# Capacity experts: every token through every expert, or tokens moved to 1280 expert slots by indirect transfers

## The chip, the core and the metric

The kernel runs on one core of a Trainium2 chip. The core has a matrix engine (TensorE, PE in the profile), a vector engine (VectorE, DVE), a scalar engine (ScalarE, ACT), a general engine (GpSimd, POOL) and SyncE (SP), which here only issues transfers. They share an on-chip memory of 128 partitions (SBUF) and a small accumulator memory (PSUM, eight banks of 128 x 512 numbers, the tensor `bank` in the code). The engines run their own programs side by side and meet at semaphores. The metric is the device time of one execution in microseconds. The granted clock is the share of TensorE's full speed that the chip gave it: 0.50 is 1.2 GHz and 1.00 is 2.4 GHz.

## The reference, cut to what matters

Eight layers work on 4096 tokens of 128 numbers, all in fp32. The change touches the sixth only, a mixture of experts with a capacity of 160 tokens for each of eight experts; the ninth expert takes the tokens that found no place.

```
probs = softmax(xf @ router_w + router_b); eid = argmax(probs)      # one expert for each token
rank  = (place of the token among those of its expert, in token order)
valid = rank < 160
buf   = zeros(8, 160, 128); buf[eid, pos] += xf * valid
h     = relu(buf @ w1 + b1)                                         # 128 -> 512, for each expert
y     = h @ w2 + b2                                                 # 512 -> 128
y_tok = y[eid, pos] * valid
yov   = relu(xf @ ow1 + ob1) @ ow2 + ob2                            # the ninth, on all tokens
out   = y_tok + yov * (1 - valid);   x = x + out
```

So at most 1280 of the 4096 tokens get the result of one of the eight experts. `xf` is the layer-normed `x`.

## The kernel before, in words

Tokens stand in `x_resid` (partition = token within a tile of 128, 32 tiles). `NB` = 8 batches of `S` = 512 tokens, `TT` = 4 tiles each. `capacity_experts` (L2720) has three blocks, and the engines meet at a barrier between them:

- `norm_stage(chip, "cn")` (L131) norms the tokens, turns them on TensorE and leaves them, features on partitions, in `xT_all`. With `keep=` it also has POOL copy the normed tokens, unturned, to another tensor (L264); the state-space layer uses that, this one does not.
- The routing block (tag `cr`, L2753 to L2823): 32 small products with the router, softmax and argmax on DVE, two products that count the tokens of each expert, ranks, and `sel`, a row of nine for each token that has a single 1: the expert whose slot it got, or the ninth. TensorE turns `sel` to `selT` (9 x 4096).
- The expert block (tag `cx`, L2844 to L2899): SP loads both weight sets of all nine experts (`w1`, `w2`, 2304 KB each). Then, for every batch, all 512 tokens go through all nine experts: 36 chunks `n`, each a 128x512 product with `w1` (L2867), a Relu on ACT (L2886), a multiplication by the spread selection on DVE (L2898) and a 128x512 product with `w2` (L2876), summed over all 36 chunks in one bank. Once per expert TensorE spreads a row of `selT` over 128 partitions with `pick` (L2864). At the end of the batch `Tail` evacuates the sum (L2915), turns it back (L2924) and adds it to `x_resid` (L2930).

All this is written out by hand: no planner sets the order. TensorE works one chunk ahead of ACT and DVE, with two buffers for each of the intermediates. After the last batch the next layer's norm (`m3n`) begins behind a barrier, so the end of this stage is passed on to the end of the program.

Of the kernel before, what the change touches and what calls it, by code (L numbers as in the profile page):

```python
# [14 lines left out]
P = 128  # L15
D = 128
# [2700 lines left out]
K6 = NE6 + 1  # L2717


def capacity_experts(chip):  # L2720
    nc, dram, bank, ident = chip.nc, chip.dram, chip.bank, chip.ident
    norm_stage(chip, "cn")
    with ExitStack() as outer:
        mo = Scope(chip, "c", outer)
        selT = mo.sb("selT", [K6, NB * S])

        with ExitStack() as ctx:
            m = Scope(chip, "cr", ctx)
# [9 lines left out]
            sel = m.sb("sel", [P, NT, K6])  # L2738
# [8 lines left out]
            sel_ready = m.sem("sel_ready")  # L2747
            turned = m.sem("turned")
            kept = m.sem("kept")
            block = ctx.enter_context(nc.Block())  # L2750
            SH = [P, NT, NE6]

            @block.sync  # L2753
            def _(sp):
                m.start(sp)
                sp.dma_start(rw[:, :], dram["w_c_r"]).then_inc(w_in, 16)
                sp.dma_start(rb[:, :], dram["w_c_rb"].partition_broadcast(P)).then_inc(w_in, 16)
                sp.dma_start(rev[:, :], dram["c_rev"]).then_inc(w_in, 16)
                sp.dma_start(upto[:, :], dram["c_upto"]).then_inc(w_in, 16)

            @block.tensor
            def _(pe):
# [4 lines left out]
                ins.then_inc(made, 1)  # L2767
                pe.wait_ge(oh_ready, AHEAD + 1)
# [3 lines left out]
                pe.wait_ge(sel_ready, AHEAD + 1)  # L2772
                for b in range(NB):
                    if b >= 2:
                        pe.wait_ge(kept, AHEAD + b - 1)
                    for t in range(TT):
                        ins = pe.transpose(bank[0:K6, 3 + b % 2, t * P:(t + 1) * P], sel[:, b * TT + t, :], ident[:, :])
                    ins.then_inc(turned, 1)

            @block.scalar  # L2780
            def _(act):
                act.wait_ge(shifted, AHEAD + 1)
                act.activation(pr[:, :, :], lg[:, :, :], ACT.Exp).then_inc(e_ready, 1)
                for b in range(NB):
                    act.wait_ge(turned, AHEAD + b + 1)
                    act.activation(selT[:, b * S:(b + 1) * S], bank[0:K6, 3 + b % 2, :], ACT.Copy).then_inc(kept, 1)

            @block.vector
            def _(dve):
                dve.wait_ge(w_in, 64)  # L2790
                link = linker(dve, dve_step, 0, 19)
                dve.wait_ge(made, AHEAD + 1)
                link(dve.tensor_tensor(lg[:, :, :], bank[:, 0, 0:NT * NE6].rearrange("p (t e) -> p t e", e=NE6),
                                       rb[:, :].rearrange("p (a e) -> p a e", a=1).to_broadcast(SH), ALU.add))
                link(dve.tensor_reduce(red[:, 0, :], lg[:, :, :], AX.X, ALU.max))
                dve.tensor_tensor(lg[:, :, :], lg[:, :, :],
                                  red[:, 0, :].rearrange("p (t a) -> p t a", a=1).to_broadcast(SH), ALU.subtract)\
                    .then_inc(shifted, 1)
# [3 lines left out]
                link(dve.tensor_tensor(pr[:, :, :], pr[:, :, :],  # L2802
                                       red[:, 1, :].rearrange("p (t a) -> p t a", a=1).to_broadcast(SH), ALU.mult))
# [16 lines left out]
                link(dve.scalar_tensor_tensor(sel[:, :, 0:NE6], rank[:, :, :], float(CAP), oh[:, :, :], ALU.is_le, ALU.mult))  # L2820
# [4 lines left out]
        with ExitStack() as ctx:  # L2825
            m = Scope(chip, "cx", ctx)
            w1 = m.sb("w1", [P, K6 * HC6, P])
            w2 = m.sb("w2", [P, K6 * HC6, D])
            b1 = m.sb("b1", [P, K6 * HC6])
            b2 = m.sb("b2", [K6, D])  # L2830
            pick = m.sb("pick", [K6, K6, P])
            rl = m.sb("rl", [P, 2, S])
            hm = m.sb("hm", [P, 2, S])
            w_in = m.dma_sem("w_in")
            spread = m.sem("spread")
            h_made = m.sem("h_made")
            rl_ready = m.sem("rl_ready")
            hm_ready = m.sem("hm_ready")
            used = m.sem("used")
            tail = Tail(m)  # L2840
            block = ctx.enter_context(nc.Block())
            N = K6 * HC6

            @block.sync  # L2844
            def _(sp):
                m.start(sp)
                sp.dma_start(w1[:, :, :], dram["w_c_1"].rearrange("p (a c) -> p a c", c=P)).then_inc(w_in, 16)
                sp.dma_start(w2[:, :, :], dram["w_c_2"].rearrange("(a p) d -> p a d", p=P)).then_inc(w_in, 16)
                sp.dma_start(b1[:, :], dram["w_c_b1"]).then_inc(w_in, 16)
                sp.dma_start(b2[:, :], dram["w_c_b2"]).then_inc(w_in, 16)  # L2850
                sp.dma_start(pick[:, :, :], dram["c_pick6"].rearrange("k (a c) -> k a c", c=P)).then_inc(w_in, 16)

            @block.tensor
            def _(pe):
                pe.wait_ge(w_in, 80)
                with pe.Fori(0, NB) as b:
                    sT = selT[:, bass.ts(b, S)]
                    for n in range(N + 1):
                        e = n // HC6
                        if n < N:  # L2860
                            if n % HC6 == 0:
                                pe.wait_ge(hm_ready, AHEAD + b * N + max(n - HC6, 0))
                                apart(pe, chip)
                                pe.matmul(bank[:, 4 + e % 2, :], pick[:, e, :], sT, start=True, stop=True).then_inc(spread, 1)  # L2864
                            pe.wait_ge(rl_ready, AHEAD + b * N + max(n - 1, 0))
                            apart(pe, chip)
                            pe.matmul(bank[:, n % 2, :], w1[:, n, :], chip.xT[:, bass.ts(b, S)], start=True, stop=True)\  # L2867
                                .then_inc(h_made, 1)
                        if n == 0:
                            pe.wait_ge(tail.yT_ready, AHEAD + b)  # L2870
                            apart(pe, chip)
                            pe.matmul(bank[:, 7, :], b2[:, :], sT, start=True, stop=False)
                        if n >= 1:
                            pe.wait_ge(hm_ready, AHEAD + b * N + n)
                            apart(pe, chip)
                            pe.matmul(bank[:, 7, :], w2[:, n - 1, :], hm[:, (n - 1) % 2, :], start=False, stop=(n == N))\  # L2876
                                .then_inc(used, 1)
# [421 lines left out]
```

## Time and profile before

| | us |
|---|---|
| median of 3 runs (7955.85 to 7973.55) | 7967.18 |
| the profiled execution | 7966.18 |
| its span, first to last instruction | 7964.4 |
| the norm block `cn`, from its first statistics to its last ACT copy | 5990.06 to 6015.1 |
| routing block, first product to last copy of `selT` | 6019.8 to 6053.2 |
| expert block, first product to last addition | 6072.1 to 6719.9 |
| the next layer's norm begins | 6720.8 |

The mean granted clock is 0.859. Positions are microseconds from the span's start. In the whole program TensorE is busy for 81% of the span, DVE 65%, POOL 43% and ACT 43%. A product of 128x512 in fp32 stands in the trace as two records (576 records for 288 products), so the start of one product and the start of the next say more than the mean of a record. POOL has no busy time between 6012 and 6722.

### The profile page before, as it was taken

How to read it: one execution, taken by the hardware profiler on the slowest of the kernel's cores; microseconds unless marked ns; L12 is line 12 of the kernel's file. 1: busy time of each engine (PE TensorE's matmuls, PEld its weight loads, DVE VectorE, ACT ScalarE, POOL GpSimd, SP SyncE). 2: the span in 40 equal slices, each digit the busy share in tenths (PEclk: the TensorE clock that was granted, in tenths of full speed). 3: DMA queues.
4: the chain of work that ended last, by engine and by line, in shares of the span. 5: the costliest groups of instructions: out<-in, count | busy, mean ns of one | idle time of the engine just before them, and what ended most of it. 6: DMA issues, size and time to landing. Idle time of an engine off the chain costs nothing. (4 is left out here: it accounts for less than half of the span.)

```text
span 7964.4 us, 188310 instructions
## 1 busy us (share of the span) xinstructions
PE 6435.9 (81%) x77572; PEld 3646.7 (46%) x77834; DVE 5195.0 (65%) x7232; ACT 3404.5 (43%) x4465; POOL 3611.4 (45%) x2158
## 2 busy tenths in 40 slices
PE   5886888888888888888888888569786998588768
PEld 2333555555555555555555555322453333233333
DVE  3555777777777777777777776565783333766533
ACT  2333555555555555555555555100452332233212
POOL 2112666666666666667666666210450001233200
PEclk7998999989999899999999998655797999677779
DMA  1000111110111111011111100000000000000000
GB/s 41 1 1 21 33 28 30 40 28 27 35 32 29 29 38 28 27 37 33 28 29 38 28 27 23 1 4 0 12 5 25 0 0 4 1 1 1 1 10 11
DMA packets 94551, 157.47 MB, mean 20 GB/s; under 512 B 26036, under 2 KB 61005, under 8 KB 93031
## 3 DMA queue, kind: packets, MB, share of 16 engines
q1 hardware_dynamic: 93798, 145.68, 6.4%
q8 instruction: 687, 11.26, 0.6%
q14 instruction: 66, 0.53, 0.0%
HBM read 35.80 MB, written 2.10 MB: 5 GB/s over the span
## 5 line engine op out<-in xcount | busy, mean ns | idle before, releaser
L1560 POOL TENSOR_TENSOR l_rn<-l_ssm,minus_half 128x16 f32<-128x16 f32 x384 | 1218.2, 3172 | 188.9 <-DVE l_ssm L1364 183.4
L1354 DVE TENSOR_TENSOR l_t<-l_qk,l_rot 128x1024 f32<-128x1024 f32 x768 | 1139.9, 1524 | 239.5 <-ACT l_qk L1472 232.7
L1142 PE MATMUL bank<-l_wqk,l_xa 128*128 128x512 f32 x1536 | 939.4, 756 | 58.3 <-issue 57.9
L1566 POOL TENSOR_TENSOR l_t<-l_t 128x512 f32<-128x512 f32 x384 | 537.0, 1398 | 522.2 <-DVE l_t L1354 522.2
L1567 POOL TENSOR_TENSOR l_t<-l_t 128x512 f32<-128x512 f32 x384 | 676.2, 1761 | 0.0
L1371 DVE TENSOR_TENSOR l_t<-l_t,l_rn 128x1024 f32<-128x1024 f32 x384 | 623.9, 1625 | 76.2 <-POOL l_rn L1560 76.2
L1575 POOL TENSOR_TENSOR l_pb<-l_pb,l_rr 128x1024 f32<-128x1024 f32 x194 | 451.9, 2329 | 403.7 <-DVE l_rr L1395 389.8
L1142 PEld LDWEIGHTS bank<-l_wqk,l_xa 128*128 128x128 f32 x1536 | 348.3, 241 | 528.7 <-issue 407.2
L1472 ACT ACTIVATE l_qk<-bank 128x512 f32<-128x512 f32 x768 | 449.1, 595 | 319.7 <-PE bank L1142 314.6
L2898 DVE TENSOR_TENSOR cx_hm<-cx_rl,bank 128x512 f32<-128x512 f32 x288 | 198.1, 688 | 447.3 <-ACT cx_rl L2886 447.3
L1379 DVE TENSOR_REDUCE l_mx<-bank 128x8 f32<-128x512 f32 x386 | 248.2, 685 | 365.8 <-PE bank L1163 365.8
L1478 ACT ACTIVATE l_sq<-l_qk 128x1024 f32<-128x1024 f32 x384 | 406.0, 1057 | 137.6 <-DVE l_ss L1359 130.9
L1359 DVE TENSOR_REDUCE l_ss<-l_sq 128x16 f32<-128x1024 f32 x384 | 463.5, 1207 | 0.0
L1149 PE MATMUL bank<-ident,l_t 128*128 128x128 f32 x3088 | 404.8, 274 | 60.8 <-DVE l_t L1371 58.9
L1149 PEld LDWEIGHTS bank<-ident,l_t 128*128 128x128 f32 x3088 | 359.7, 142 | 197.5 <-DVE l_t L1371 99.7
L1529 ACT ACTIVATE l_pb<-l_pb 128x512 f32<-128x512 f32 x386 | 233.1, 628 | 492.0 <-DVE l_pb L1383 491.5
L1177 PE MATMUL bank<-l_pt,l_vb 64*64 64x32 f32 x12416 | 300.9, 230 | 160.2 <-issue 159.0
L1163 PE MATMUL bank<-l_kT,l_qT 64*32 64x64 f32 x24704 | 310.5, 225 | 139.7 <-issue 139.7
L2886 ACT ACTIVATE cx_rl<-bank,cx_b 128x512 f32<-128x512 f32 x288 | 197.9, 687 | 445.7 <-PE bank L2867 445.7
L1237 PE MATMUL bank<-l_wv,l_xa 128*128 128x256 f32 x1536 | 380.5, 391 | 2.6 <-ACT l_qk L1472 1.6
L1163 PEld LDWEIGHTS bank<-l_kT,l_qT 64*32 64x32 f32 x24704 | 263.8, 105 | 236.2 <-issue 236.2
L1184 PE MATMUL bank<-l_ot,l_wo 128*128 128x512 f32 x784 | 363.5, 596 | 2.5 <-ACT l_ot L1538 2.5
(532 smaller groups left out, 12898.4 us busy)
## 6 DMA issues: line engine op xcount, KB each, us to landing
l_vb<-l_va SPq DMA_DIRECT2D x192, 384.0 KB, 3.4
l_vb<-l_va SPq DMA_DIRECT2D x192, 96.0 KB, 3.2
l_wqk<-in_w_l_qk SPq DMA_DIRECT2D x48, 128.0 KB, 2.7
l_xa<-xT_all SPq DMA_DIRECT2D x48, 128.0 KB, 3.2
l_xa<-xT_all SPq DMA_DIRECT2D x48, 127.8 KB, 2.8
m0a_az<-in_c_alibi SPq DMA_DIRECT2D x4, 1024.0 KB
l_wv<-in_w_l_v SPq DMA_DIRECT2D x24, 128.0 KB, 3.7
l_wo<-in_w_l_o SPq DMA_DIRECT2D x6, 512.0 KB, 5.4
```

What stands on the lines that cost most here:

```text
L1142: pe.matmul(bank[:, t % 2, :], xa[:, t * P:(t + 1) * P], wqk[:, j, :], start=True, stop=True)\
L1149: ins = pe.transpose(bank[:, 2 + g, t * P:(t + 1) * P], t1[:, (j - 1) % 2, u:u + 2, :].rearrange("p a e -> p (a e)"), ident[:, :])
L1163: ins = pe.matmul(bank[WIN * t:WIN * t + WIN, 4 + jh, col:col + LD], qT[rows, g, at0:at0 + WIN], kT[rows, g, at0:at0 + LD], start=False, s ...
L1354: ins = dve.tensor_tensor(per_head(to), per_head(qk[:, units, :]), table, ALU.mult)
L1359: dve.tensor_reduce(ss[:, h, :], sq[:, :, :], AX.X, ALU.add).then_inc(ss_made[h], 1)
L1371: dve.tensor_tensor(part, part, rn[:, h, :].rearrange("p (u a) -> p u a", a=1).to_broadcast([P, 2 * LU, LD]), ALU.mult).then_inc(scaled[h], 1)
L1472: act.activation(qk[:, LU * t:LU * t + LU, :], bank[:, t % 2, :].rearrange("p (u e) -> p u e", e=LD), ACT.Copy).then_inc(qk_kept[t], 1)
L1478: act.activation(sq[:, :, :], qk[:, 2 * LU * h:2 * LU * h + 2 * LU, :], ACT.Square).then_inc(sq_made[h], 1)
L1560: pool.tensor_tensor(rn[:, h, :], ssm[:, h, :], chip.mhalf[:, 0:2 * LU], ALU.pow).then_inc(rn_ready[h], 1)
L1566: pool.tensor_tensor(t1[:, j % 2, units, lo], t1[:, j % 2, units, lo], t2[:, units, hi], ALU.add)
L1567: pool.tensor_tensor(t1[:, j % 2, units, hi], t1[:, j % 2, units, hi], t2[:, units, lo], ALU.add)\
L1575: pool.tensor_tensor(part, part, rr[:, :].rearrange("p (u a) -> p u a", a=1).to_broadcast([P, 16, LD]), ALU.mult).then_inc(p_ready, 1)
```

## The change

The routing and the expert block become one block (tag `cx`), and what is computed by whom changes:

- The norm keeps the normed tokens in `c_xn` (one POOL copy for each batch).
- DVE works out two row numbers for every token: `to_row`, its slot (expert x 160 + rank) or a row of its own behind the 1280 slots, and `from_row`, its slot or the zero row 1280; and `over`, 1 for a token without a slot.
- POOL scatters all 4096 token rows (512 bytes each) to `slot_x` in HBM with 32 indirect transfers of 128 rows. SP has cleared the 1280 slots before that, and reads them back to SBUF (`bk`) when all 32 have landed.
- The ninth expert runs on all 4096 tokens (`overflow`, `turn_y`, `add_over`): batches 0 to 4 before the slots are read, 5 to 7 after the eight experts. Its result is multiplied by `over` as it is added to `x_resid`.
- The eight experts run on their 160 slots each (128x160 products), ten 128x128 turns before them and ten behind.
- SP writes the results to `slot_y`, POOL fetches each token's row with 32 indirect transfers to `yg`, and DVE adds `yg` to `x_resid`.

Gone are `sel`'s turn, `selT`, `pick`, the spread products and the DVE multiplications. The 8 x 82 products of 128x512 (36 with `w1`, 36 with `w2`, nine spreads and a bias for each batch) become 64 of 128x512 and 64 of 128x160.

```diff
     with ExitStack() as outer:
         mo = Scope(chip, "c", outer)
-        selT = mo.sb("selT", [K6, NB * S])
+        xn_all = mo.sb("xn", [P, NT, D])
+        slot_x = nc.dram_tensor("slot_x", [SLOTS + NB * S, D], F32)
+        slot_y = nc.dram_tensor("slot_y", [SLOTS + 1, D], F32)
+        norm_stage(chip, "cn", keep=xn_all)
...
             @block.sync
+                sp.dma_start(w1[:, OV:, :], ...).then_inc(over_in, 16)
+                sp.dma_start(w2[:, OV:, :], ...).then_inc(over_in, 16)
+                sp.dma_start(b1[:, :], dram["w_c_b1"]).then_inc(over_in, 16)
+                sp.dma_start(b2[:, :], dram["w_c_b2"]).then_inc(over_in, 16)
+                sp.wait_ge(zeroed, AHEAD + 1)
+                sp.dma_start(slot_x[0:SLOTS, :].rearrange("(p r) d -> p (r d)", p=P), zeros[:, :]).then_inc(cleared, 16)
+                sp.dma_start(slot_y[SLOTS:SLOTS + 1, :], zeros[0:1, 0:D]).then_inc(cleared, 16)
+                sp.dma_start(w1[:, 0:OV, :], ...).then_inc(rest_in, 16)
+                sp.dma_start(w2[:, 0:OV, :], ...).then_inc(rest_in, 16)
+                sp.wait_ge(scattered, 16 * NT)
+                sp.dma_start(bk[:, :, :], slot_x[0:SLOTS, :].rearrange("(i p) d -> p i d", p=P)).then_inc(slots_in, 16)
+                sp.wait_ge(e_kept, AHEAD + 3)
+                sp.dma_start(slot_y[0:SLOTS, :].rearrange("(i p) d -> p i d", p=P), ye[:, :, :]).then_inc(slots_out, 16)
...
             @block.tensor
+                def overflow(b):
+                    for n in range(HC6 + 1):
+                        if n < HC6:
+                            pe.wait_ge(rl_ready, at(HC6 * b + n - 1))
+                            if b == 0 and n < 2:
+                                pe.wait_ge(rows_ready, AHEAD + 1)
...
+                            pe.matmul(bank[:, n % 2, :], w1[:, OV + n, :], chip.xT[:, b * S:(b + 1) * S], start=True, stop=True)\
+                                .then_inc(h_made, 1)
...
+                        if n >= 1:
+                            pe.wait_ge(rl_ready, AHEAD + HC6 * b + n)
+                            pe.matmul(bank[:, 4 + b % 2, :], w2[:, OV + n - 1, :], rl[:, (n - 1) % 2, :], start=(n == 1), stop=(n == HC6))\
+                                .then_inc(h_used, 1)
...
+                for b in range(EARLY):
+                    overflow(b)
+                    if b >= 1:
+                        turn_y(b - 1)
+                turn_y(EARLY - 1)
+                pe.wait_ge(slots_in, 16)
+                pe.wait_ge(y_added, AHEAD + EARLY)
...
+                for e in range(NE6 + 1):
+                    if e < NE6:
+                        for n in range(HC6):
...
+                            pe.matmul(bank[:, n, 0:CAP], w1[:, e * HC6 + n, :], bT[:, e * CAP:(e + 1) * CAP], start=True, stop=True)\
+                                .then_inc(e_made, 1)
+                    if e >= 1:
...
+                            ins = pe.matmul(bank[:, 4 + (e - 1) % 2, 0:CAP], w2[:, (e - 1) * HC6 + n, :], re[:, (e - 1) % 2, n, :],
+                                            start=(n == 0), stop=(n == HC6 - 1))
+                        ins.then_inc(e_used, 1)
...
+                for b in range(EARLY, NB):
+                    overflow(b)
+                    if b > EARLY:
+                        turn_y(b - 1)
+                turn_y(NB - 1)
...
             @block.vector
-                link(dve.tensor_reduce(red[:, 0, :], sel[:, :, 0:NE6], AX.X, ALU.add))
-                dve.tensor_scalar(sel[:, :, NE6], red[:, 0, :], -1.0, 1.0, ALU.mult, ALU.add).then_inc(sel_ready, 1)
+                dve.tensor_reduce(red[:, 0, :], sel[:, :, :], AX.X, ALU.add)
+                link(dve.tensor_tensor(rank[:, :, :], rank[:, :, :], across(first[:, :]), ALU.add))
+                dve.tensor_scalar(over[:, :], red[:, 0, :], -1.0, 1.0, ALU.mult, ALU.add)
+                link(dve.tensor_tensor(rank[:, :, :], rank[:, :, :], sel[:, :, :], ALU.mult))
+                dve.tensor_tensor(own_row[:, :], own_row[:, :], over[:, :], ALU.mult)
+                link(dve.tensor_reduce(slot[:, :], rank[:, :, :], AX.X, ALU.add))
+                dve.tensor_tensor(to_row[:, :], own_row[:, :], slot[:, :], ALU.add)
+                dve.scalar_tensor_tensor(from_row[:, :], over[:, :], float(SLOTS), slot[:, :], ALU.mult, ALU.add).then_inc(rows_ready, 1)
...
+                dve.wait_ge(y_added, AHEAD + NB)
+                for b in range(NB):
+                    dve.wait_ge(gathered[b], 16 * TT)
+                    xb = chip.x[:, b * TT:(b + 1) * TT, :]
+                    dve.tensor_tensor(xb, xb, yg[:, b * TT:(b + 1) * TT, :], ALU.add).then_inc(x_added, 1)
+
+            @block.gpsimd
+            def _(pool):
+                pool.memset(zeros[:, :], 0.0).then_inc(zeroed, 1)
+                pool.wait_ge(rows_ready, AHEAD + 1)
+                pool.wait_ge(cleared, 32)
+                for n in range(NT):
+                    pool.indirect_dma_start(slot_x[:, :], bass.IndirectOffsetOnAxis(ap=to_row[:, n:n + 1], axis=0), xn_all[:, n, :], None)\
+                        .then_inc(scattered, 16)
+                pool.wait_ge(slots_out, 16)
+                for n in range(NT):
+                    pool.indirect_dma_start(yg[:, n, :], None, slot_y[:, :], bass.IndirectOffsetOnAxis(ap=from_row[:, n:n + 1], axis=0))\
+                        .then_inc(gathered[n // TT], 16)
```

TensorE's row in the kernel before, from the counting products on (`selT` turns, then the loop over batches: a spread product, a `w1` product, the bias product, and chunks):

```order
L2771 MATMUL bank<-cr_oh,ones 128x256
L2777 MATMUL bank<-ident,cr_sel 9x128 x32
L2727 UNCONDITIONAL_BRANCH
L2853 UNCONDITIONAL_BRANCH
L2856 UNCONDITIONAL_BRANCH
L2856 ISA
L2864 ISA
L2864 MATMUL bank<-c_selT,cx_pick 128x512
L2867 REGISTER_ALU
L2867 MATMUL bank<-xT_all,cx_w 128x512
```

Now TensorE goes from the counting products straight to the ninth expert's batches; at the end of the fifth stand the turns of its result (L2875), of the ten slot tiles (L2888), and then the 128x160 products of the eight experts (L2900, L2907):

```order
L2866 MATMUL bank<-cx_rl,cx_w 128x512 x2
L2875 MATMUL bank<-ident,cx_yT 128x128 x8
L2888 MATMUL bank<-ident,cx_bk 128x128 x10
L2900 MATMUL bank<-cx_bT,cx_w 128x160 x8
L2907 MATMUL bank<-cx_re,cx_w 128x160 x4
L2900 MATMUL bank<-cx_bT,cx_w 128x160 x4
L2907 MATMUL bank<-cx_re,cx_w 128x160 x4
```

The slot tiles thus stand behind 40 products of the ninth expert, and 24 more follow the eight experts.

POOL, between the norm of this layer and that of the next, before and now:

```order
-L79 ISA x3
+L79 ISA
+L3039 UNCONDITIONAL_BRANCH
+L3041 MEMSET cx_zeros 128x1280
+L3045 DMA slot_x<-c_xn,cx_to_row 5376x128 x32
+L3049 DMA cx_yg<-slot_y,cx_from_row 128x128 x32
```

POOL had nothing there before; now it issues 64 transfers, in two rows of 32.

## Rows read from the trace of the kernel before

**Rows 1.** Groups by line, 6072 to 6722: busy us, mean ns | idle, releaser.
```profile
L2876 PE MATMUL bank<-cx_hm,cx_w 128*128 128x512 f32 x576 | 308.2, 617 | 5.0 <-DVE cx_hm L2898 5.0
L2898 DVE TENSOR_TENSOR cx_hm<-cx_rl,bank 128x512 f32<-128x512 f32 x288 | 198.1, 688 | 447.3 <-ACT cx_rl L2886 447.3
L2886 ACT ACTIVATE cx_rl<-bank,cx_b 128x512 f32<-128x512 f32 x288 | 197.9, 687 | 445.7 <-PE bank L2867 445.7
...
L2924 PE MATMUL bank<-ident,cx_yT 128*128 128x128 f32 x32 | 5.0, 279 | 6.9 <-ACT cx_yT L2915 6.9
L2915 ACT ACTIVATE cx_yT<-bank 128x512 f32<-128x512 f32 x8 | 4.8, 597 | 16.6 <-PE bank L2876 16.6
```
**Rows 2.** Windows: length, PE, PEld, DVE, ACT, POOL busy, clock, DMA share, GB/s.
```profile
6016.00:6034.00 18.00, 13.82 (x64) 13.72 (x64) 0.26 (x1) 0.00 (x0) 0.00 (x0) 0.50 0.04 9
...
6054.00:6072.00 18.00, 0.00 (x0) 0.00 (x0) 0.00 (x0) 0.00 (x0) 0.00 (x0) 0.52 0.84 266
6072.00:6080.00 8.00, 7.94 (x9) 2.40 (x10) 0.69 (x1) 0.69 (x1) 0.00 (x0) 0.50 0.00 0
6080.00:6717.00 637.00, 625.09 (x1333) 227.14 (x1331) 202.19 (x294) 201.44 (x294) 0.00 (x0) 0.99 0.00 0
```
**Rows 3.** Timeline (start, length): two spreads one expert apart, and the end.
```profile
6110.71 1.12 PE L2864 MATMUL bank<-c_selT,cx_pick 9*128 x2
...
6119.14 1.12 PE L2864 MATMUL bank<-c_selT,cx_pick 9*128 x2
...
6719.20 0.69 DVE L2930 TENSOR_TENSOR x_resid<-x_resid,bank 128x512 f32 x1 [2.88 <-PE bank L2924]
```
**Rows 4.** Timeline, the end of routing on DVE.
```profile
6044.86 0.42 DVE L2820 SCALAR_TENSOR_TENSOR cr_sel<-cr_tmp,cr_oh 128x256 f32<-128x256 f32 x1
6045.32 0.42 DVE L2821 TENSOR_REDUCE cr_red<-cr_sel 128x32 f32<-128x256 f32 x1
6045.77 0.20 DVE L2822 TENSOR_SCALAR cr_sel<-cr_red 128x32 f32<-128x32 f32 x1
```
**Rows 5.** The L264 view: POOL's copy in the state-space norm, and its register step.
```profile
L264 POOL COPY s_xn<-sn_xn x8: 607/609/616, 5574.6 to 5593.1; 128x512 f32 x6, 128x512 f32<-128x512 f32 x2
L264 POOLq FUSED_REGOPS  x6: 55/65/79, 5574.5 to 5588.4; - x6
```
**Rows 6.** Timeline of the expert block's first products, TensorE.
```profile
6072.06 2.07 PE L2864 MATMUL bank<-c_selT,cx_pick 9*128 x2 [19.47 <-DMA cx_pick<-in_c_pick]
...
6074.06 2.08 PE L2867 MATMUL bank<-xT_all,cx_w 128*128 x2
```
**Rows 7.** Groups by form, 5560 to 5600: a DVE step like the new addition.
```profile
L1884 DVE SCALAR_TENSOR_TENSOR e_acc<-bank,e_oh,e_acc 128x128 f32<-128x128 f32 x8 | 2.8, 351 | 0.3
```
**Rows 8.** DMA issues: KB each, median us from issue to landing.
```profile
l_wqk<-in_w_l_qk SPq DMA_DIRECT2D x48, 128.0 KB, 2.7
...
l_wo<-in_w_l_o SPq DMA_DIRECT2D x6, 512.0 KB, 5.4
```
**Rows 9.** SP's timeline: the loads of the expert block.
```profile
6054.94 0.83 SPq L2848 DMA_DIRECT2D cx_w<-in_w_c  x1
6055.83 11.48 SPq L2849 DMA_DIRECT2D cx_b<-in_w_c_b  x1
```
**Rows 10.** Groups by form, POOL: the cheapest powers and the costliest addition.
```profile
L2661 POOL TENSOR_TENSOR sx_rr<-sx_ve,minus_half 128x4 f32<-128x4 f32 x8 | 10.9, 1367 | 41.5 <-DVE sx_ve L2550 41.5
...
L2602 POOL TENSOR_TENSOR x_resid<-x_resid,s_xn 128x4096 f32<-128x4096 f32 x1 | 9.8, 9767 | 0.0
```
**Rows 11.** Timeline, m3n: four products of 128x128, early and late.
```profile
6727.07 2.08 PE L217 MATMUL bank<-m3n_wv,m3n_xt 128*128 128x128 f32 x8 [0.69 <-ACT m3n_xt L242]
...
6745.19 1.16 PE L217 MATMUL bank<-m3n_wv,m3n_xt 128*128 128x128 f32 x8 [0.83 <-ACT m3n_xt L242]
```
**Rows 12.** The L225 view: turns in two norms with a value product.
```profile
L225 PE MATMUL bank<-ident,bn_xn x32: 421/421/447, 5023.3 to 5049.7; 128*128 128x128 f32 x32
...
L225 PE MATMUL bank<-ident,m3n_xn x32: 272/273/444, 6725.3 to 6746.5; 128*128 128x128 f32 x32
```

More of the change, by code:

```diff
@@ L2737, in capacity_experts @@
             tot = m.sb("tot", [P, 2, NT, NE6])
-            sel = m.sb("sel", [P, NT, K6])
+            sel = m.sb("sel", [P, NT, NE6])
             red = m.sb("red", [P, 4, NT])
-            w_in = m.dma_sem("w_in")
+            over = m.sb("over", [P, NT])
+            slot = m.sb("slot", [P, NT])
+            own_row = m.sb("own_row", [P, NT])
+            part = m.sb("part", [P, 1])
+            first = m.sb("first", [P, NE6])
+            to_row = m.sb("to_row", [P, NT], mybir.dt.uint32)
+            from_row = m.sb("from_row", [P, NT], mybir.dt.uint32)
+            zeros = m.sb("zeros", [P, SLT * D])
+            w1 = m.sb("w1", [P, K6 * HC6, P])
+            w2 = m.sb("w2", [P, K6 * HC6, D])
+            b1 = m.sb("b1", [P, K6 * HC6])
+            b2 = m.sb("b2", [K6, D])
+            b2c = m.sb("b2c", [P, K6])
+            rl = m.sb("rl", [P, 2, S])
+            yT = m.sb("yT", [P, 2, S])
+            bk = m.sb("bk", [P, SLT, D])
+            bT = m.sb("bT", [P, SLOTS])
+            re = m.sb("re", [P, 2, HC6, CAP])
+            yTe = m.sb("yTe", [P, SLOTS])
+            ye = m.sb("ye", [P, SLT, D])
+            yg = m.sb("yg", [P, NT, D])
+            w_in = m.dma_sem("w_in")
+            over_in = m.dma_sem("over_in")
+            rest_in = m.dma_sem("rest_in")
+            cleared = m.dma_sem("cleared")
+            scattered = m.dma_sem("scattered")
+            slots_in = m.dma_sem("slots_in")
+            slots_out = m.dma_sem("slots_out")
+            gathered = [m.dma_sem(f"gathered{b}") for b in range(NB)]
             made = m.sem("made")
@@ new lines, in _ @@
+                turn_y(EARLY - 1)
+                pe.wait_ge(slots_in, 16)
+                pe.wait_ge(y_added, AHEAD + EARLY)
+                for j in range(3):
+                    pe.wait_ge(s_kept, at(j - 1))
+                    for i in turns(j):
+                        ins = pe.transpose(bank[:, 6 + j % 2, i % 4 * P:(i % 4 + 1) * P], bk[:, i, :], ident[:, :])
+                    ins.then_inc(s_turned, 1)
+                pe.wait_ge(rest_in, 32)
+                pe.wait_ge(s_kept, AHEAD + 3)
@@ new lines, in _ @@
+                pe.wait_ge(ye_ready, AHEAD + NE6)
+                for j in range(3):
+                    pe.wait_ge(e_kept, at(j - 1))
+                    for i in turns(j):
+                        ins = pe.transpose(bank[:, 6 + j % 2, i % 4 * P:(i % 4 + 1) * P], yTe[:, i * P:(i + 1) * P], ident[:, :])
+                    ins.then_inc(e_turned, 1)
+                for b in range(EARLY, NB):
+                    overflow(b)
+                    if b > EARLY:
+                        turn_y(b - 1)
@@ new lines, in _ @@
+                for b in range(EARLY):
+                    add_over(b)
+                for j in range(3):
+                    k = len(turns(j)) * P
+                    dve.wait_ge(s_turned, AHEAD + j + 1)
+                    dve.tensor_copy(bT[:, 4 * j * P:4 * j * P + k], bank[:, 6 + j % 2, 0:k]).then_inc(s_kept, 1)
+                for e in range(NE6):
+                    for n in range(2, HC6):
+                        dve.wait_ge(e_made, AHEAD + HC6 * e + n + 1)
+                        dve.wait_ge(e_used, at(e - 1))
+                        dve.tensor_scalar(re[:, e % 2, n, :], bank[:, n, 0:CAP], b1[:, e * HC6 + n:e * HC6 + n + 1], 0.0, ALU.add, ALU.max)\
+                            .then_inc(rd_ready, 1)
```

206 lines of the change are left out of this document (112 added, 94 removed).

## The prediction

> **What bounds the kernel now.** I read the windows of the stage first, then its groups by line, then its timeline. In the windows TensorE is busy for 625.1 of 637 us between 6080 and 6717, at a granted clock of 0.99 (2.4 GHz), and all others are far below [rows 2]. The groups say the same from the other side: ACT and DVE each work 198 us and stand idle for 446 us, each released by the step before it, while TensorE's products wait 5 us for DVE [rows 1]. So the expert block is bound by TensorE, and the timeline gives its beat: an expert on 512 tokens takes 6119.14 - 6110.71 = 8.43 us [rows 3]. It holds nine products of 128x512 (four with `w1`, four with `w2`, one spread), so 0.94 us each with their stalls. 72 such experts are 607 us. The block ends at 6719.20 + 0.69 = 6719.9 [rows 3]. Ahead of it TensorE waits 18 us for weights, with the DMA engines 84% busy [rows 2].
>
> **What is removed, and what remains on TensorE.** The 72 beats, the turn of `sel` and the wait for the weights go: all between 6045.3 and 6719.9 is replaced. In its place I follow one chain of waits.
>
> *Rows ready.* The choice of slots (L2820) ends at 6045.28 [rows 4]. After it DVE now has four steps over 256 elements (0.46 us from start to start, as in [rows 4]) and four over 32 elements (0.20): 4 x 0.46 + 4 x 0.20 = 2.6 us. The norm's POOL copy takes 0.61 us per batch beside other work [rows 5]; the last one stands alone, so I add 0.6. The five new steps ahead of the router's result and the copy of `b2` lie under the 13.8 us of router products [rows 2]. Row numbers are ready at 6045.3 + 2.6 + 0.6 = 6048.5; the ninth expert and the scatter start there. The weights of the ninth are asked for before 6020 and are a ninth of what landed in 17.1 us, so they are there; those of the eight have until 6100.
>
> *Five batches of the ninth expert.* Each is 8 products and a turn: 8 x 0.94 + 0.63 (32 turns in 5.0 us, so four in 0.63 [rows 1]) = 8.1 us, five are 40.6. ACT has 4 x 0.69 + 0.60 = 3.4 us per batch [rows 1], DVE 4 x 0.35 = 1.4 [rows 7], both hidden. The first products are slow: they took 2.0 us each at a granted clock of 0.50 for the first 8 us of work [rows 2, 6]; four of them at 2.0 instead of 0.94 are +4.3. The last turn and its addition: ACT 0.6, turn 0.63, DVE 1.4, hand-overs 0.4, together 3.0. They end at 6048.5 + 40.6 + 4.3 + 3.0 = 6096.4.
>
> *Scatter, the unknown.* POOL issues nothing in the trace of before, so the price T of one indirect transfer of 128 rows has to be bounded. From below: `w2` went as 4608 rows of 512 bytes with 2.4 MB of `w1` and small loads in 17.1 us (issue at 6054.94, TensorE freed at 6072.06 [rows 6, 9]), which makes 0.48 us for 128 rows. From above, if every transfer waited for the one before to land: 2.7 us, the landing of 128 KB [rows 8]. Between them lies what POOL needs to work in software on a small operand: a power of 128x4 takes 1.37 us [rows 10]. I take T = 1.4, as it is a POOL instruction that works out something for each of 128 partitions. Then 32 T = 44.8, the last lands 2.7 later: 6096.0. The gather may cost more than the scatter, since over 2800 tokens read the same zero row; that is inside the upper bound.
>
> *Slots in, experts, slots out.* Reading 1280 rows of 512 bytes: 1024 such rows took 5.4 us [rows 8], times 1.25 is 6.8: 6102.8. TensorE is free at 6096.4, so the scatter is late by 6.4 us. Ten turns and their copies, in three groups that follow each other (DVE 0.69 per full group): 3.0. The 64 products of 128x160: four of 128x128 with their own weights take 1.16 us at full clock and 2.08 at the low one [rows 11], 0.29 each; with 160 columns I take 0.30, 19.2 in all. ACT's and DVE's share per expert (three and two short steps) is below TensorE's 2.4 us. For the first hand-over 0.5, and 3.0 for the low clock after the idle time: 22.7, so 6128.5. Last evacuation and turns back 3.6, writing 1280 rows 6.8: 6138.9.
>
> *Gather and end.* 32 T + 2.7 for the landing + 0.7 for the last addition = 48.2: 6187.1. The last three batches of the ninth run beside it (3 x 8.1 + 3.0 = 27 us, from 6128.5 to 6156) and cost nothing; without that cover they would cost 27 us. TensorE then has been idle for 31 us when the next norm starts. The norm of the batch-softmax layer (`bn`), which is the same work, spent 26.4 us from first to last turn at 421 ns a turn; `m3n`, after a busy TensorE, 21.2 us at 273 ns [rows 12]. I count +5.2 us.
>
> **The sum.** 6187.1 - 6719.9 + 5.2 = -527.6 us. The profiled execution took 7966.2 (7966.18, with 1.8 us around its span), a microsecond below the median of the runs; that gives 7438.6, say 7439. With T left open the time is 7966.2 + (6097.5 + 64 T - 6719.9) + 5.2 = 7349 + 64 T for T of 1.2 or more. Below that TensorE, not the scatter, sets the start of the experts.
>
> One rule bears on T. The Trainium skill, "DMA: Bandwidth & Descriptors", section "Anatomy of one DMA", gives a transfer issued by GpSimd about 2.0 us fixed plus its bytes over 436 GB/s, 2.15 us for 64 KB; an estimate with that as T would be 7349 + 138 = 7487. It is a price of one transfer alone, and no row here shows whether the fixed part overlaps from one to the next; the landing of SP's transfers, 2.7 us, did not hold up SP [rows 8, 9].
>
> **Rivals.**
>
> *A, the transfers hide.* If T is near its lower bound, the scatter is over before the fifth batch and the gather takes 15.4 + 2.7 us, to 6151. The chain is then TensorE's: experts begin at 6096.4, end at 6119.1 (3.0 + 19.7, no idle time and no low clock), the late batches at 6146.4, and the eight additions of 0.69, which stand behind them on DVE, at 6151.9. Time 7966.2 - 568.0 + 5.2 = 7403. For it: SP issues in 0.3 to 0.8 us when nothing is in its way [rows 9]. Against it: POOL's small software steps cost more than 1 us [rows 10].
>
> *B, one by one.* If each transfer is paid until it lands, T = 2.7: 7349 + 173 = 7522. For it: SP itself stood 11.48 us in one issue behind 4608 rows [rows 9], so a ring can hold its issuer. Against it: 128 rows are a thirty-sixth of that.
>
> *C, TensorE stays at its low clock.* All products of the stage as in the first 8 us, 2.0 us each: the early batches take 5 x 17.1 + 3.0 and end at 6137.0, the experts and turns 43 us more, the late batches 3 x 17.1 + 3.0 + 5.5 and end at 6235, level with the gather. That is 48 us later than my chain: 7487. For it: nothing between 5990 and 6080 ran above half. Against it: with the same dense products the clock was full from 6080 on [rows 2], and the ninth expert is as dense.
>
> *D, slower: POOL pays for each row.* If POOL takes one register-sized step for each of the 128 row numbers, at the longest such step in the trace, 79 ns [rows 5], a transfer costs 10.1 us and the time is 7349 + 647 = 7996, 30 us more than before. It decides from T = 9.64 us, or 75 ns a row, on. For it: 8192 rows are addressed one by one, and POOL is the engine that does such things in software. Against it: only an addition of 4096 elements per partition costs as much on POOL, 9.8 us [rows 10]. The Trainium skill, "GPSIMD Engine Reference", section "Performance pitfalls for Q7 kernels", speaks for D: it gives small read commands, "e.g. one per gather index", about 102 cycles each without overlap; an estimate with the 1.2 GHz of "Trainium Architecture — The Big Picture" is 85 ns a row, 10.9 us a transfer and 8046 us. No row of before shows it at work in a transfer.
>
> **Chances.** My case, T from 0.9 to 2.0, is 0.62; it spans 7413 (6096.4 + 36.5 + 32 T ends at 6161.7) to 7477. A is 0.14, B 0.14, C 0.06, D 0.04. The range 7400 to 7525 takes in A, B and C and both bounds of T but for their edges; D and worse prices stay out. A measurement of this kernel tells a difference of 0.2%, 16 us, from none. Every case but D is hundreds of microseconds faster, so faster 0.95, slower 0.04, and 0.01 for landing within 16 us.
>
> **What would show it.** POOL's 32 issues of L3045 in a row at about 1.4 us, from 6048.5 to 6093; SP's read of `slot_x` landing near 6103 with TensorE idle before it for about 6 us; products of the ninth expert at 0.94 us or less, clock near 1; the experts in 20 to 23 us; TensorE done near 6156 and the last addition near 6187, released by a transfer; turns of 421 ns in the next norm. I am wrong if POOL's spacing is below 0.9 or above 2.0 us, if the late batches end after the gather, or if transfers land much later than they are issued.

## The result, and the profile after

The changed kernel takes 7408.33 us (median of 4 runs, 7404.71 to 7434.28) beside 7968.84 us of the kernel before on the same chip: the ratio is 0.9306, interval 0.9282 to 0.933. I had forecast 7439, and 7400 to 7525 as the range. The range held. The median lies just below the 7413 to 7477 that I gave to my own case, between it and the 7403 of rival A, so the time alone does not tell the two apart; the traces below do.

Two executions of one kernel differ by up to 20 us outside this stage: from the first turn of the norm `m3n` to the first of `gn`, a later norm, the changed kernel took 849.3 us in one profile and 829.7 in another, and over all twelve profiles this same stretch of code took 829.4 to 855.8. So I measure the stage inside a profile, from the first turn of the norm `cn` to the first turn of `m3n`. Before it is 6725.3 - 5994.8 = 730.5 us, after it 6194.1 - 6005.8 = 188.3. The profiled execution of after took 7434.28 us; it came to the stage 11.0 us later than that of before, without any part of the change ahead of it. All its times below stand 11.0 us too late beside the forecast's.

The first view is the groups of the stage (line, engine, operation, count, then busy us and mean ns, then idle time and releaser). It answers to [rows 1].

```profile
L2866 PE MATMUL bank<-cx_rl,cx_w 128*128 128x512 f32 x64 | 34.5, 631 | 0.0
L2858 PE MATMUL bank<-xT_all,cx_w 128*128 128x512 f32 x64 | 33.4, 626 | 6.3 <-DVE cx_from_row L3004 6.3
L3049 POOL DMA_INDIRECT cx_yg<-slot_y,cx_from_row x32 | 31.2, 974 | 44.6 <-DMA slot_y<-cx_ye 35.1 <-issue 9.4
L3045 POOL DMA_INDIRECT slot_x<-c_xn,cx_to_row x32 | 30.9, 967 | 41.3 <-DVE cx_from_row L3004 31.8 <-issue 9.5
...
L2900 PE MATMUL bank<-cx_bT,cx_w 128*128 128x160 f32 x64 | 11.8, 340 | 0.6 <-issue 0.6
L2907 PE MATMUL bank<-cx_re,cx_w 128*128 128x160 f32 x64 | 9.8, 299 | 0.0
```

TensorE's 308 us of products with `w2` in [rows 1] are 34.5 + 9.8, and two POOL lines that did not exist stand beside them. In each, 9.4 or 9.5 us of idle time are charged to "issue": 31 gaps of 0.30 us between one transfer and the next. POOL is occupied for 0.97 + 0.30 = 1.27 us by each.

The second view is the timeline (start, length, engine, line), from the end of routing to the first turns of the slots. It answers to [rows 4, 6].

```profile
6059.54 0.18 DVE L3004 SCALAR_TENSOR_TENSOR cx_from_row<-cx_over,cx_slot 128x32 uint32<-128x32 f32 x1
...
6060.03 1.23 POOL L3045 DMA_INDIRECT slot_x<-c_xn,cx_to_row  x1 [31.82 <-DVE cx_from_row L3004]
...
6099.45 0.96 POOL L3045 DMA_INDIRECT slot_x<-c_xn,cx_to_row  x1 [0.30 <-issue]
...
6100.95 0.66 PE L2875 MATMUL bank<-ident,cx_yT 128*128 128x128 f32 x4 [0.34 <-ACT cx_yT L2936]
6101.72 0.37 SPq L2832 DMA_DIRECT2D cx_bk<-slot_x  x1
...
6106.19 2.48 PE L2888 MATMUL bank<-ident,cx_bk 128*128 128x128 f32 x10 [4.57 <-DMA cx_bk<-slot_x]
```

Scatter and early batches start together and end together (the last transfer has landed when SP starts at 6101.72, TensorE's last early turn ends at 6101.61; its last addition on DVE ends at 6102.81), and TensorE then waits 4.57 us for the slots. The same view from the end of the experts on, to the next norm, answers to the last row of [rows 3]:

```profile
6128.82 0.39 ACT L2949 ACTIVATE cx_yTe<-bank,cx_b2c 128x160 f32<-128x160 f32 x1 [0.69 <-PE bank L2907]
...
6131.63 0.37 SPq L2834 DMA_DIRECT2D slot_y<-cx_ye  x1
...
6135.54 0.99 POOL L3049 DMA_INDIRECT cx_yg<-slot_y,cx_from_row  x1 [35.12 <-DMA slot_y<-cx_ye]
...
6154.08 0.66 PE L2875 MATMUL bank<-ident,cx_yT 128*128 128x128 f32 x4 [0.34 <-ACT cx_yT L2936]
...
6174.81 1.34 POOL L3049 DMA_INDIRECT cx_yg<-slot_y,cx_from_row  x1 [0.30 <-issue]
...
6185.83 0.69 DVE L3037 TENSOR_TENSOR x_resid<-x_resid,cx_yg 128x512 f32<-128x512 f32 x1 [4.24 <-DMA cx_yg<-slot_y,cx_from_row]
...
6194.09 1.09 PE L225 MATMUL bank<-ident,m3n_xn 128*128 128x128 f32 x4 [39.35 <-DVE m3n_xn L195]
```

The late batches are over at 6154.7, the last gather is issued at 6174.81, but the last addition starts only at 6185.83: the last transfer needs 11 us to land. Landing grows along the row, from 2.5 us for the first four transfers to 11.05 for the 28th: a backlog builds up. The DMA part of the page, cut to the gather (6130 to 6190), says where that comes from (queue: packets, MB, share of 16 engines; issues with the median us to landing):

```profile
q0 software_dynamic: 1024, 2.10, 60.9%
...
slot_y<-cx_ye SPq DMA_DIRECT2D x1, 640.0 KB, 3.6
cx_yg<-slot_y,cx_from_row POOLq DMA_INDIRECT x32, 7.2
```

and cut to the scatter (6050 to 6104):

```profile
q0 software_dynamic: 1024, 2.10, 11.3%
...
slot_x<-c_xn,cx_to_row POOLq DMA_INDIRECT x32, 2.2
```

The same number of packets and bytes takes 0.609 x 60 = 36.5 us of all 16 DMA engines when they are fetched, 0.113 x 54 = 6.1 when they are scattered. The windows of after show the clock (length, busy of PE, PEld, DVE, ACT, POOL, then granted clock, DMA share, GB/s):

```profile
6060.00:6064.00 4.00, 4.00 (x5) 1.64 (x6) 0.00 (x0) 1.02 (x2) 3.15 (x3) 0.50 0.10 33
...
6070.00:6105.00 35.00, 31.27 (x84) 13.21 (x82) 5.54 (x20) 14.36 (x21) 23.10 (x25) 1.00 0.19 63
6105.00:6112.00 7.00, 5.25 (x20) 4.55 (x21) 2.38 (x5) 0.79 (x2) 0.00 (x0) 0.60 0.06 17
...
6163.00:6177.00 14.00, 0.00 (x0) 0.00 (x0) 1.39 (x2) 0.00 (x0) 10.10 (x11) 0.50 0.89 42
```

TensorE starts at 1.2 GHz (0.50), is at 2.4 GHz for the dense products, falls back for a few us (0.60 over 6105 to 6112) after its idle 4.57 us, and the DMA engines are 89% busy for 42 GB/s while the gather runs.

### The profile page after: what moved, and what is told of

Same layout as the page of the kernel before. It is cut to its first block and busy times, and to the rows that moved or that the text cites. A ratio compares the mean times of both kernels' runs of the same rounds, so it can differ in the third digit from the quotient of the medians.

```text
span 7432.5 us, 183616 instructions
## 1 busy us (share of the span) xinstructions
PE 5869.0 (79%) x76505; PEld 3457.9 (47%) x76767; DVE 5017.1 (68%) x7010; ACT 3228.9 (43%) x4225; POOL 3677.3 (49%) x2231
## 5 line engine op out<-in xcount | busy, mean ns | idle before, releaser
L1177 PE MATMUL bank<-l_pt,l_va 64*64 64x32 f32 x12416 | 307.9, 235 | 66.5 <-issue 66.5
L626 DVE TENSOR_REDUCE m0a_mx<-bank 128x2 f32<-128x1024 f32 (+3 forms) x256 | 210.4, 822 | 210.2 <-PE bank L453 210.2
```

The costliest lines, as they stand in the source:

```text
L1177: ins = pe.matmul(bank[LD * jh:LD * jh + LD, 2 + c, col:col + WIN], v[keys, (j - 2) % LPH, t, ch:ch + LD], pt[keys, jh * 4 + g * 2 + a, t ...
```

## The experiments

My theory after the result: two chains bound the stage in turn, POOL's spacing of 1.27 us (scatter, gather) and TensorE's in-order work between them; and the slow landing of the gather comes from the one zero row that over 2800 tokens fetch. The rivals were a price per row, a slow landing of all reads, and an idle TensorE that lowers the next norm's clock. Ratios are to the kernel before, measured beside each.

**The changed kernel again** (no edit).

> The changed kernel once more, unaltered, to see how its stages repeat. The first profiled execution took 7434 us, the other three 7405 to 7408, while its stages ahead of the change already ran 11 us later than in the kernel before. Theory (those 11 us are scatter between executions and belong to no step of the change): time 7400 to 7415, and the stage from the first turn of this layer's norm to the first turn of the next norm is again 188 us (before: 730.5). Rival (the profile shows the stage as it is and the other runs had a faster stage): a stage of 165 to 175 us.

Measured: 7417.97 us, ratio 0.9324 (0.9305 to 0.9342), stage 190.0 us. The stage repeats within 2 us; the total moves by 10 us for reasons outside, and is 3 us above the 7400 to 7415 expected.

**A zero row for each token.** `slot_y` has 4096 zero rows instead of one, and a token that lost its slot reads its own:

```
-  slot_y = dram_tensor([SLOTS + 1, D])
+  slot_y = dram_tensor([SLOTS + NB * S, D])      # cleared by four DMAs
-  from_row = over * SLOTS + slot
+  from_row = own_row + slot
```

> Every token without a slot fetches a zero row of its own (4096 rows cleared early) instead of all fetching row 1280. The gather's transfers land 2.4 to 11.1 us after issue (median 7.2) though POOL issues one each 1.25 us, and the DMA engines are 89 to 94% busy at only 42 GB/s. Theory (the common row is what holds them): landing falls to about 2.4 us, as in the scatter (2.2), the last addition comes about 8 us sooner, near 7400 us in all. Rival (reading 512-byte rows from HBM for POOL's ring is that slow wherever they lie): landing stays at 7 and the time within 2 us of the changed kernel.

Measured: 7404.46 us, ratio 0.9302 (0.9279 to 0.9324), stage 182.7. Its issues and its queue in 6112 to 6165, against those of after above:

```profile
q0 software_dynamic: 1024, 2.10, 13.3%
...
cx_yg<-slot_y,cx_from_row POOLq DMA_INDIRECT x32, 2.4
```

13.3% of a similar span instead of 60.9%, and 2.4 us to landing instead of 7.2. One issue still takes POOL 944 ns in the median. From the first gather to the last addition it takes 6158.73 - 6116.14 = 42.6 us, against 6165.00 - 6114.40 = 50.6 in the repeat of after: -8.0. With rows of their own, reads land about as quickly as the scatter's writes (2.4 and 2.2 us); sharing the row is the cause. One thing is not separated: the own rows of neighbouring tokens also lie side by side, and rows that are distinct but scattered were not tried. (The first four transfers of after, whose tokens come first in the ranks and so should mostly have slots of their own, land in 2.5 us, which speaks for the shared row; how many of them have slots is not on record.) The total's gain can't be told from noise; the stage's, 5.6 us against after and 7.3 against its repeat, can.

**No gather.** The fetches and the eight additions are left out:

```
-  for n in range(NT): pool.indirect_dma_start(yg[:, n, :], ..., slot_y, from_row[:, n])
-  for b in range(NB): dve.tensor_tensor(xb, xb, yg[...], ALU.add)
```

> The 32 gathers and the eight additions of their result are left out, so the output lacks the eight experts' results; all else stays. Theory (the gather is exposed behind the late batches): the stage ends with the last addition of the ninth expert, 6155.9 instead of 6186.5, 30.5 us sooner, near 7377 us. Rival (the next norm and the late batches would take the time anyway, or the gather slows them): 10 to 20 us sooner.

Measured: 7383.18 us, ratio 0.9282 (0.9254 to 0.9309), stage 156.9. The gather's part that nothing covers is 188.3 - 156.9 = 31.4 us, 33.1 against the repeat. Without it, TensorE's late batches end the stage, as the theory had it (30.5 us sooner); the rival's 10 to 20 us are refuted.

**Send back instead of fetch.** Each slot row carries the number of its token, and POOL scatters the ten tiles of results to a table by token, which SP then reads plainly:

```
-  for n in range(NT): pool.indirect_dma_start(yg[:, n, :], ..., slot_y, from_row[:, n])
+  idx = bk[:, :, D]                               # token number beside the row
+  for i in range(10): pool.indirect_dma_start(y_tok, idx[:, i], ye[:, i, :])
+  for b in range(NB): sp.dma_start(yg[b], y_tok[b * S:(b + 1) * S])
```

> The slots carry their token's number along (rows of 132 numbers), so ten scatters of 128 rows send the results to the tokens' rows of a cleared table, and SP reads that table back in eight plain loads, in place of the write of slot_y (3.9 us) and 32 gathers (50.3 us). Theory (the price is one POOL issue of 1.26 us for each indirect transfer and the common row): 10 x 1.26 + 2.2 + about 11 for 2 MB in 512-byte rows = 26 us instead of 54, so 27 us sooner, near 7381, and the late batches of the ninth expert end level with it. Rival (price is per row and landing is slow in either direction): at most 10 us sooner.

Measured: 7371.97 us, ratio 0.9261 (0.9237 to 0.9284), stage 161.5. Its timeline:

```profile
6106.09 0.96 POOL L3061 DMA_INDIRECT y_tok<-cx_ye,cx_idx  x1 [31.92 <-DVE cx_ye L3039]
...
6119.68 5.21 SPq L2839 DMA_DIRECT2D cx_yg<-y_tok  x8
...
6130.62 4.90 DVE L3046 TENSOR_TENSOR x_resid<-x_resid,cx_yg 128x512 f32<-128x512 f32 x8
```

Ten issues in place of 32, over before TensorE is; the eight additions are released by TensorE's last batch and no longer by a transfer. This beats both kernels: its interval lies below that of the repeat of after. It changes several things at once (fewer issues, no common row, a plain read at the end), and only the common row's part is known apart, from the run with a zero row for each token.

**The same, with the additions in another order.** The additions of slot results are put between those of the late batches:

```
-  for b in range(5, 8): add_over(b)
-  for b in range(8): add_slots(b)
+  add_over(5); for b in range(5): add_slots(b)
+  for b in (6, 7): add_over(b); add_slots(b - 1)
+  add_slots(7)
```

> As send_back (stage 161.5 us, TensorE the bound, eight additions of 0.61 us each standing alone behind its last batch), with the additions of the fetched results for batches 0 to 4 ahead of the last two additions of the ninth expert. Theory: the last addition comes 2 to 4 us sooner, stage 158 to 160 us. Rival (the eight plain loads, the last of which lands near 6130, set the end): no change.

Measured: 7378.39 us, ratio 0.9285 (0.9251 to 0.9318), stage 158.3. In the stage the 3 us are there (two additions of fetched results behind the last of the ninth expert's, not eight), in the total they are not to be seen.

**All eight batches early, and only three.** `EARLY = 5` becomes 8, and 3.

> All eight batches of the ninth expert stand ahead of the slots (EARLY = 8), none beside the gather. Theory (three late batches lie hidden under the gather, the first five under the scatter): the early part ends 23 us later, the slots are read 19.7 us before TensorE takes them, and the stage from norm to norm is 188 + 20 = 208 us; 7425 to 7440 in all. Rival (TensorE's total work sets the stage wherever it stands): no change, 188 us.

> Three batches ahead of the slots, five beside the gather. Theory (the scatter and POOL's price per transfer set the start of the experts, the gather the end; five late batches take 40 us of its 50): the stage stays at 188 us within 3, with TensorE idle for some 20 us before the slots and its clock low at the experts' start. Rival (the balance of 5 and 3 is what makes it fit): 10 us or more longer.

Measured: with eight 7435.96 us, 0.9348 (0.9319 to 0.9377), stage 206.2; with three 7391.41 us, 0.9302 (0.9265 to 0.9338), stage 188.8. The intervals of both ratios overlap that of the repeat of after, so the stages carry the reading. First turns of the slots with eight:

```profile
6103.74 1.07 PE L2888 MATMUL bank<-ident,cx_bk 128*128 128x128 f32 x8 [1.30 <-issue]
```

and with three:

```profile
6074.19 2.59 PE L2888 MATMUL bank<-ident,cx_bk 128*128 128x128 f32 x10 [19.82 <-DMA cx_bk<-slot_x]
```

With eight, the slots had been asked for at 6079.17 and lay ready for some 20 us while TensorE finished the batches that stand ahead of them in its program: three batches of 7.68 us less the 4.57 us of idle time they fill are 18.5, measured 17.9. With three TensorE waits 19.82 us and the stage is as long as with five: the scatter's pace sets it. In these runs a batch ahead of the slots is free as long as it ends with the scatter, and costs its full length beyond.

**Half the rows, a quarter of the rows.** The scatter takes partitions 0 to 63 of each tile, the gather 0 to 31:

```
-  indirect(slot_x, to_row[:, n], xn_all[:, n, :]);      indirect(yg[:, n, :], slot_y, from_row[:, n])
+  indirect(slot_x, to_row[0:64, n], xn_all[0:64, n, :]); indirect(yg[0:32, n, :], slot_y, from_row[0:32, n])
```

> Each scatter sends only the tokens of the first 64 partitions and each gather fetches only those of the first 32, with the additions on 32 partitions; the rest of the rows is left out of the output. Theory (POOL pays for a transfer, not for a row): issues stay 1.25 to 1.27 us apart. Rival D in part (POOL pays for each row): 0.63 us apart in the scatter, 0.32 in the gather. Between: a fixed part and a part per row, to be read from the three spacings for 128, 64 and 32 rows.

Measured (one execution): 7401.25 us, stage 175.6. The views of its two lines (shortest, median, longest ns; first and last start):

```profile
L3045 POOL DMA_INDIRECT slot_x<-c_xn,cx_to_row x32: 887/892/1156, 6035.8 to 6073.2; - x32
...
L3049 POOL DMA_INDIRECT cx_yg<-slot_y,cx_from_row x32: 852/860/906, 6109.2 to 6145.3; - x32
```

against those of after:

```profile
L3045 POOL DMA_INDIRECT slot_x<-c_xn,cx_to_row x32: 954/958/1232, 6060.0 to 6099.5; - x32
...
L3049 POOL DMA_INDIRECT cx_yg<-slot_y,cx_from_row x32: 940/944/1336, 6135.5 to 6174.8; - x32
```

Start to start that is 37.4 / 31 = 1.21 us for 64 rows against 39.5 / 31 = 1.27 for 128, and 36.1 / 31 = 1.16 for 32 against 39.3 / 31 = 1.27: 1.1 ns per row both times, and, as an estimate that extends this line, 1.13 us for no row at all. The scatter was measured at 128 and 64 rows, the gather at 128 and 32. The spacing thus falls a little below the 1.25 to 1.27 us expected, to nowhere near the 0.63 and 0.32 of the rival: nearly all of the price is one of the instruction.

This run shows one thing more about the common row, which it still has. Its DMA part in 6100 to 6160:

```profile
q0 software_dynamic: 1024, 0.53, 3.3%
...
cx_yg<-slot_y,cx_from_row POOLq DMA_INDIRECT x32, 2.3
```

With 32 rows per transfer instead of 128, the same shared row does no harm: 2.3 us to landing. So sharing as such does not hold the transfers up. That it takes more reads of one row than are served between two issues fits both runs and the growing landing, but was not tested further.

**TensorE kept busy beside the gather.** 38 further products of 128x512 into a bank nobody reads stand behind the last late turn. It was run, one execution each, with the kernel before:

```
+  for k in range(38): pe.matmul(bank[:, 3, :], w1[:, OV, :], xT[:, 0:S])
```

> TensorE does 38 further products of 128x512 into a bank nobody reads, behind its last late turn, so that it is busy until just before the next norm (m3n) instead of idle for some 40 us. The disputed term is my +5.2 us: turns of m3n at 421 ns after an idle time. Theory (idle does not set it): m3n's turns are 273 ns or 421 ns as it falls, and a turn of 421 ns here would show it best. Rival (the idle time sets it): 273 ns for certain, since TensorE comes straight from full-clock work. A single 273 ns fits both, so this run can only refute the rival. The stage keeps its 188 to 190 us, since the products lie beside the gather.

> The kernel before, unchanged, profiled a second time. TensorE works in the expert block until 3 us before the last addition, and waits some 6 us for m3n. If the idle time set the clock of the norm, its turns are 273 ns again; if it falls either way between executions they can be 421 ns. The stage, from the first turn of cn to that of m3n, should be within 2 us of the 730.5 us of the first profile, and its start within 15 us of 5994.8.

Measured: 7416.11 us, stage 188.3, and 7946.94 us, stage 730.4 (it began at 5979.1, 15.7 us earlier than in the first profile, just outside the 15 expected). First of the run with the further products: a window, the first turn in the timeline, and the turns of `m3n` (the L225 view).

```profile
6150.00:6165.00 15.00, 15.00 (x36) 6.64 (x35) 1.87 (x3) 0.00 (x0) 4.07 (x4) 1.00 0.78 38
...
6172.78 1.09 PE L225 MATMUL bank<-ident,m3n_xn 128*128 128x128 f32 x4 [6.75 <-DVE m3n_xn L195]
...
L225 PE MATMUL bank<-ident,m3n_xn x32: 421/421/447, 6172.8 to 6199.2; 128*128 128x128 f32 x32
```

and the last two of the repeat of after:

```profile
6173.26 1.08 PE L225 MATMUL bank<-ident,m3n_xn 128*128 128x128 f32 x4 [39.66 <-DVE m3n_xn L195]
...
L225 PE MATMUL bank<-ident,m3n_xn x32: 272/273/444, 6173.3 to 6194.5; 128*128 128x128 f32 x32
```

TensorE came from full clock and 6.75 us of idle time into slow turns. The profile of after idled 39.35 us and turned at 421 ns, its repeat idled 39.66 and turned at 273. Over the twelve profiles, `m3n` turned at 421 ns in five (after, no gather, three early, eight early, this one) and at 273 ns in seven, both profiles of before among them. The length of the idle time does not set it: 273 ns came after 6.25 to 39.66 us, 421 ns after 6.75 to 63.25.

The granted clock says what differs. Windows of after, then of its repeat, from the first turn on:

```profile
6194.00:6198.00 4.00, 3.22 (x14) 2.85 (x15) 3.13 (x15) 0.60 (x1) 1.85 (x4) 0.50 0.01 2
6198.00:6220.00 22.00, 17.47 (x73) 15.06 (x72) 13.35 (x63) 7.16 (x12) 10.14 (x17) 0.50 0.00 1
...
6173.00:6177.00 4.00, 3.05 (x13) 2.69 (x14) 3.12 (x15) 0.60 (x1) 1.85 (x4) 0.50 0.01 2
6177.00:6179.00 2.00, 1.31 (x8) 0.91 (x7) 1.75 (x11) 1.19 (x2) 0.49 (x2) 0.63 0.03 8
6179.00:6195.00 16.00, 10.24 (x72) 7.93 (x70) 12.44 (x54) 6.42 (x11) 10.16 (x16) 1.00 0.00 0
```

In all twelve profiles the clock is at 0.50 when the norm's first turn starts, in the run with the further products too, where it had fallen in the idle time. In seven it rises to 1.00 some 5 us later (9 in one), in five it stays at 0.50 for the whole norm. Why the same work brings it up in one execution and not in another is open.

## Why the prediction was right, step by step

| step | forecast us | measured us |
|---|---|---|
| five early batches, with slow start and last turn | 47.9 | 43.0 |
| spacing T of the transfers | 1.4 | 1.27 |
| scatter, first issue to the read of the slots | 47.5 | 41.7 |
| slots in | 6.8 | 4.5 |
| turns of the slots | 3.0 | 3.0 |
| experts, to the end of their products | 22.7 | 19.6 |
| last evacuation and turns back | 3.6 | 2.8 |
| slots out | 6.8 | 3.9 |
| gather, first issue to last addition's end | 48.2 | 51.0 |
| from there to the first turn of `m3n` | 5.4 | 7.6 |
| stage, first turn of `cn` to that of `m3n` | 197.7 | 188.3 |

The 5.4 is what the kernel before takes from 6719.9 to 6725.3; the prediction left that gap unchanged without saying so. The rows from the scatter on, with a start 0.5 us later than forecast, add up to the 9.4 us by which the stage is shorter than forecast.

*Rows ready* was right: 6048.5 and 11.0 us of delay from before the stage make 6059.5, and DVE ended at 6059.72.

*The structure* was right: scatter and early batches end level, TensorE idles for a few us, the late batches hide beside the gather, a transfer releases the last addition. Each rival is refuted by one row: A by a spacing of 1.27 us, B by 1.27 us against a landing of 2.2, C by the clock of 1.00 in 6070 to 6105, D by 1.1 ns a row where it needed 75. Two of their sums were off, without effect on the range: by the prediction's own terms A's gather ends at 6147.6 and not 6151 (the additions at 6151.9 set its time anyway), and C's late batches at 6239.8 and not 6235, which makes 7491 instead of 7487. The Trainium skill, "GPSIMD Engine Reference", section "Performance pitfalls for Q7 kernels", with its 102 cycles for a read command per index, does not describe these transfers. The price of a transfer alone in the Trainium skill, "DMA: Bandwidth & Descriptors", section "Anatomy of one DMA" (about 2.0 us fixed; with the bytes an estimate of 2.15), is close to the landing of 2.2 us, and the spacing of 1.27 us shows that it overlaps from one transfer to the next.

*The unknown* was mis-sized a little: T = 1.27 puts my formula at 7349 + 64 x 1.27 = 7430. Taking the nearest instruction of POOL that works on few elements per partition [rows 10] was a good guide, the more so as the cost turned out not to depend on the rows.

*The gather's landing* was wrong. I had 2.7 us behind the last issue and dismissed the shared zero row as "inside the upper bound" of T. It isn't a matter of POOL's spacing at all: with 128 rows to a transfer it lengthens the landing to 11 us. I gave the row a place in the wrong term; the zero rows of one's own took 8.0 us out.

*Slots in and out* were too dear by 5.2 us together: I scaled a load of 512 KB [rows 8] to 640 KB by its length, where that load stood among others. A *batch* takes 7.68 us, not 8.1, so five are 2 us less, and the slow start cost some 2 us instead of 4.3, since the clock was at 0.88 over 6064 to 6070 already. The 8.1 came too high because I took 0.94 us a product from a block that also spreads its gates to all partitions and multiplies by them on DVE, with stalls of its own. That this is the reason is argued, not shown.

*The gap before `m3n`* grew by 2.2 us, from 5.4 to 7.6. The barrier between the blocks takes longer there: DVE waits 3.0 us for it behind the last addition, and 1.1 with the send-back. Why is open.

*The norm's +5.2 us* failed as a step. Its value came out by chance in the profile of after (26.4 us from first to last turn at 421 ns), but the cause I gave, TensorE's idle time, is refuted. The trace of before already spoke against it, in the first turns of the two norms that [rows 12] compare:

```profile
5023.34 1.09 PE L225 MATMUL bank<-ident,bn_xn 128*128 128x128 f32 x4 [6.24 <-DVE bn_xn L195]
...
6725.30 1.08 PE L225 MATMUL bank<-ident,m3n_xn 128*128 128x128 f32 x4 [6.25 <-DVE m3n_xn L195]
```

TensorE had idled equally long before both, 6.24 and 6.25 us, and one ran at 421 ns, the other at 273.

The sum for the profiled pair: 11.0 before the stage, -542.2 in it, -0.7 behind it make -531.9, which is 7434.28 - 7966.18. I forecast -532.8 in the stage and +5.2 behind. That the profiled time comes within 5 us of the forecast is luck: the 11.0 us ahead of the stage offset the 9.4 that the stage is shorter. The median of 7408.33 is 30.7 us below the forecast; the stage explains 9.4 of them, and the other 21 lie outside it, where I had counted the norm's 5.2, and are of the size by which executions differ there. The medians differ by 7968.84 - 7408.33 = 560.5 in the first comparison and by 7952.19 - 7417.97 = 534.2 in the second; the stage's 542.2 lies between.

## What to carry to other kernels

An indirect transfer issued by POOL has a price per instruction (1.27 us here, of which 0.14 us come from its 128 rows): count instructions, not rows, and turn a gather over all tokens into a scatter over the used slots where few are used. Don't let all idle readers share one dummy row where whole transfers of 128 rows read it one behind the other; at 32 rows to a transfer it did no harm here. Put independent TensorE work in front of a wait only as far as it ends with the wait: in the run with eight early batches, what went beyond delayed the whole stage.

## What the runs showed of the hardware

2.10 MB fetched in rows of 512 bytes, most of them the same row, kept the 16 DMA engines 60.9% busy over 60 us; with a row for each token it was 13.3% over 53 us, for the same bytes. Landing: 7.2 us median and 11 us at the end, against 2.4. With 32 rows to a transfer and the one shared row it was 2.3 (one execution).

POOL spaces indirect transfers by 1.27 us for 128 rows of 512 bytes in both directions, 1.21 for 64 (scatter) and 1.16 for 32 (gather), whether they land in 2.2 or in 7.2 us: over the 32 transfers of the gather a slow landing did not hold POOL up.

The same norm ran at 273 or at 421 ns a turn in two executions of one kernel, after 39.66 and 39.35 us of idle TensorE, and likewise after 6.25 (before) and 6.75 us (the run with further products). The clock was at 0.50 at its first turn every time; it rose to 1.00 within 9 us in seven profiles of twelve.
